# A pipelined transformer block on one core: the loop over pairs of blocks written out

## The diff under test

`run_blocks` calls the body 16 times with whole numbers instead of opening a loop. Each engine's program then holds 16 blocks one behind the other; every count and offset is a constant, and the arguments that leave out the front part in the last blocks are worked out from the block's number. `first` no longer has to ask whether the number is a register. The work of the engines and its order within each engine are the same.

```diff
         def run_blocks(body_of):
-            eng, body = body_of
-            body(0, 0)
-            body(1, 1)
-            with eng.Fori(1, blocks // 2 - 1) as j:
-                body(j * 2, 0)
-                body(j * 2 + 1, 1)
-            body(blocks - 2, 0, rows_left=False)
-            body(blocks - 1, 1, rows_left=False, front_left=False)
+            _, body = body_of
+            for b in range(blocks):
+                body(b, b % 2, rows_left=b < blocks - 2, front_left=b < blocks - 1)
 
         def first(b, n=1):
-            return isinstance(b, int) and b < n
+            return b < n
```

## What the kernel has to compute

```python
def reference(x, pe, attn_W, attn_b, Wg, W1, b1, W2, b2):
    h = pe[x]                                       # (32, 256, 128)
    h = h + attention(layernorm(h), attn_W, attn_b)
    return h + ffn(layernorm(h), Wg, W1, b1, W2, b2)

def ffn(x, Wg, W1, b1, W2, b2):
    probs = softmax(einsum('btd,de->bte', x, Wg))   # 8 experts
    top_p, _ = top_k(probs, 2)
    top_p = top_p / sum(top_p, axis=-1, keepdims=True)
    out = zeros_like(x)
    for i in range(2):
        w_in = x * top_p[..., i:i + 1]
        h = gelu(einsum('btd,edf->ebtf', w_in, W1) + b1[:, None, None, :], approximate=False)
        out = out + einsum('ebtf,efd->btd', h, W2) + sum(b2, axis=0)
    return out
```

## Where the time went without the edit

| | |
|---|---|
| time, median of three runs | 926.27 us (926.11 to 926.4) |
| the profiled execution's own time | 926.04 us |
| its span in the profile | 924.2 us |
| VectorE busy | 831.5 us (90%) |
| ScalarE busy | 705.5 us (76%) |
| GpSimd busy | 631.1 us (68%) |
| instruction queues | 50 packets, 0.50 MB |

### One profiled run, no edit

One profiled execution on the slowest core, in us unless ns is written; L12 is line 12 of the kernel. 1 busy time (PEld: TensorE's weight loads), 2 busy tenths in 40 slices (PEclk: granted clock), 3 DMA queues, 4 the chain that ended last, 5 costly groups with the idle time before them and its releaser, 6 DMA issues.

```text
span 924.2 us, 13187 instructions
## 1 busy us (share of the span) xinstructions
PE 894.4 (97%) x3502; PEld 602.0 (65%) x3502; DVE 831.5 (90%) x1261; ACT 705.5 (76%) x820; POOL 631.1 (68%) x607
## 2 busy tenths in 40 slices
PE   6679999999999999999999999999999999999998
PEld 4456666666666676665666666666666667666664
DVE  5789989999889999899989998899988999999996
ACT  2468878787877878687786888778787787887884
POOL 3448777776767877577674777668676787756755
PEclk9899999999999999999999999999999999999999
DMA  7744253543525354252543526254352535423351
GB/s 229 149 102 95 67 126 69 126 92 69 111 61 125 69 125 91 59 112 52 121 90 69 111 60 134 61 118 98 68 108 64 125 69 125 91 46 79 69 104 34
DMA packets 42964, 87.13 MB, mean 94 GB/s; under 512 B 11885, under 2 KB 22129, under 8 KB 42914
## 3 DMA queue, kind: packets, MB, share of 16 engines
q0 software_dynamic: 18752, 66.33, 35.0%
q1 hardware_dynamic: 24162, 20.30, 7.7%
HBM read 29.47 MB, written 6.82 MB: 39 GB/s over the span
## 4 chain that ended last, share of the span: by engine, by line
PE 86%; DVE 6%; issue 4%; POOL 1%; DMA 1%; ACT 1%; DVEq 0%; ACTq 0%; POOLq 0%
PE acc L888 33%; PE z L793 12%; PE z L795 12%; PE z L794 12%; PE acc L794 3%; PE acc L795 3%; DVE ring L683 3%; PE acc L793 3%; PE even L800 2%; PE odd L851 1%; DVE s_lo L595 1%; PE even L821 1%; PE odd L835 1%; DVE w_lo L595 1%; PE odd L836 1%
## 5 line engine op out<-in xcount | busy, mean ns | idle before, releaser
L494 ACT ACTIVATE ring<-ring,cols 128x1024 f32<-128x1024 f32 x512 | 572.6, 1144 | 166.6 <-DVE ring L683 166.4
L683 DVE TENSOR_TENSOR ring<-z,w_raw 128x1024 f32<-128x1024 f32 x512 | 602.1, 1214 | 53.3 <-PE z L795 21.0
L397 POOL TENSOR_TENSOR ring<-ring 128x512 f32<-128x512 f32 x320 | 443.3, 1430 | 209.3 <-ACT ring L494 127.0
L888 PE MATMUL acc<-ring,w_sb 128*128 128x512 f32 x768 | 392.1, 593 | 0.0
L793 PE MATMUL z<-x_hi,w_hi 128*128 128x512 f32 x512 | 335.7, 656 | 1.4 <-DVE w_lo L595 0.9
L795 PE MATMUL z<-x_hi,w_lo 128*128 128x512 f32 x512 | 203.1, 397 | 0.0
L794 PE MATMUL z<-x_lo,w_hi 128*128 128x512 f32 x512 | 203.0, 397 | 0.0
L888 PEld LDWEIGHTS acc<-ring,w_sb 128*128 128x128 f32 x768 | 145.1, 189 | 36.4 <-issue 2.4
L793 PEld LDWEIGHTS z<-x_hi,w_hi 128*128 128x128 f32 x512 | 97.7, 191 | 85.3 <-issue 58.7
L794 PEld LDWEIGHTS z<-x_lo,w_hi 128*128 128x128 f32 x512 | 98.0, 191 | 73.4 <-issue 69.5
L595 DVE TENSOR_TENSOR s_lo<-ring,s_hi 128x512 fp32r<-128x512 f32 x128 | 114.4, 893 | 7.8 <-ACT s_hi L462 7.8
(11 more groups left out here) (113 smaller groups left out, 562.1 us busy)
## 6 DMA issues: line engine op xcount, KB each, us to landing
ring<-ring POOLq DMA_DIRECT2D x96, 512.0 KB, 4.6
w_raw<-gate_by_token SPq DMA_DIRECT2D x15, 512.0 KB, 3.6
out_h<-w_raw SPq DMA_DIRECT2D x16, 256.0 KB, 2.3
row_q_k_v_by_id<-ring SPq DMA_DIRECT2D x5, 448.0 KB
w_raw<-in_L_ffn_W SPq DMA_DIRECT2D x1, 2048.0 KB, 8.3
rows<-row_q_k_v_by_id,ids_now POOLq DMA_INDIRECT x60, 4.1
ring<-in_L_tok_pe SPq DMA_DIRECT2D x2, 280.0 KB
row_q_k_v_by_id<-ring SPq DMA_DIRECT2D x5, 52.0 KB
```

Of the source, the lines that this page charges most:

```text
L397: pool.tensor_tensor(sum_slot(c), sum_slot(c), part_slot(c), ALU.add).then_inc(s_ok, 1)
L494: act.activation(both_slots(c), both_slots(c), ACT.Gelu, bias=b1_col[:, c:c + 1]).then_inc(g_ok, 1)
L683: dve.tensor_tensor(both_slots(c), both, gate_all[:, par], ALU.mult).then_inc(zs_ok, 1)
L888: mm = te.matmul(acc[par][:], w2_sb[:, c, :], sum_slot(c), **ends)
```

## Measured

Change in run time: -0.87%.

The written-out kernel takes 918.0 us (median, 917.84 to 918.84) against 926.19 us in the runs beside it: ratio 0.9913, 95% interval 0.9896 to 0.9931. It is faster by 8.2 us.

A forecast was written before the change was run, and what follows sets the result against it. TensorE, busy for 97% of the span, was taken to bound the kernel. 926.3 - 5.4 for five jumps = 920.9 us, put at 920.4 in case a mid-pass stop also goes; range 916.0 to 925.5.

The forecast's parts named there:

- a jump costs about 1 us, five times: Jumps backwards of the loop: two blocks take 108.81 us with one, 107.74 without; 1.07 us each, five removed, 5.4 us.
- The route to TensorE: Behind a jump VectorE issues nothing for 1.39 and 1.78 us; TensorE waits for free PSUM banks, hiding only part.
- The stop in the middle of a pass: A stop of 1.20 us at 422.96, not at a jump: let stay; if it also goes, 920.4 instead of 920.9 us.
- the loop's counts and offsets cost nothing: Offsets and waits worked out from the loop's register become constants; off TensorE's path, given nothing.
- the other side, 938 us: VectorE or TensorE runs dry fetching new code about once per block, 16 x 1.07 - 5.4 = 11.7 us more; slower 0.12.

## Looking back

### Why the prediction was right, and where it was not

The prediction was 920.4 us, faster, within 916.0 to 925.5; the kernel takes 918.0.

**The main cause.** The time before was lost through VectorE's loop. With VectorE's program alone written out, and the loop left in the four other engines, the kernel takes 917.66 us beside 926.55 before: the whole gain. With VectorE alone left in the loop it takes 924.65. Just behind each of the five jumps backwards VectorE issued nothing for 1.4 to 1.6 and again for about 1.8 us, which cost 4.60 us in all. In one block in the middle of a pass one instruction of VectorE's took 4.08 us where it took 1.40 in the written-out kernel, and that cost 3.92.

**The sum.** The forecast was a gain of 5.9 us: 5.4 for the jumps, and half a microsecond in case the stop in the middle of a pass went too. The traces show 4.60 and 3.92 us, less 0.57 us by which the kernel before was ahead at the end of block 0. So the jumps came out 0.8 us smaller and the stop 3.4 us larger than allowed for. Nearly half of the gain came from a stop that the prediction had let stay: that the time falls inside the range owes this part to the width of the range, not to the reasoning.

**That a jump costs about 1 us, five times: right.** I had it from the store times of blocks with a jump and without one, 1.07 us each and 5.4 together. Against the written-out kernel the blocks behind the jumps lost 0.87 to 0.99 us, 4.60 together. Most of the difference is the pace without a jump: I took 107.74 us for two blocks from the first pass, and two written-out blocks take 107.93.

**The route to TensorE: wrong.** I had TensorE waiting for free PSUM banks. The profile has only two such waits, 0.5 us together, and neither stands behind a jump. TensorE waited five times for ScalarE's copy of k, 2.0 us together, because ScalarE's program has gelus ahead of that copy, and these came late behind VectorE's scalings; smaller delays follow further on in the attention of the same block.

**The stop in the middle of a pass: the step that was mis-sized.** I read its 1.20 us in the chain of waits, let it stay, and gave its possible end half a microsecond. It was worth 3.92 us. The 1.20 us was only the last part of a VectorE stop in which the next scaling started 4.00 us after the start of the instruction ahead of it (1.32 us in the written-out kernel); that instruction itself lasted 4.08 us. TensorE then ran dry for 1.59 us, and after that ran at a granted clock of 0.54 and 0.60 for some 4 us, near the lower of its two levels, 1.2 GHz. A store-to-store time would have shown it: the block's neighbours differ by 3.9 us between passes (112.74 us for that pair of blocks, 108.8 to 108.9 for the others with a jump).

The stop stood in the same place in a second trace of the kernel before and cost 3.95 us. It was gone whenever VectorE was written out, but also when VectorE alone looped, so VectorE's loop by itself does not bring it about. No packet of instruction code came in near it. The instruction that lasted ended 0.56 us after the third of three adds on GpSimd. The same instruction takes longer than 1.2 us 187 times in the eight traces, each time ending 0.55 to 0.56 us after such an add, and near the end of the written-out kernel one takes 3.44 us. So VectorE was held up, as I read it, beside GpSimd's adds; no run moved those alone. Why it had to outlast three adds in that block, and one in the same place of the other blocks of the loop, is open.

**That the loop's counts and offsets cost nothing: right.** With VectorE alone looping over four blocks a pass, blocks between its jumps take the 53.97 us of the written-out kernel; with the four other engines looping over two, they take 53.96 or 53.97.

**That new code could run an engine dry in every block (the other side, 938 us): it didn't happen.** All blocks but the last take 53.97 us written out, and 58 packets of instruction code, 0.71 MB, came in where 50 packets, 0.50 MB, did before. The Trainium skill, "Runtime: NRT & Kernel Launch", section "Instruction fetch mechanics", says that code is streamed ahead of a straight program and that this is mostly hidden; the trace agrees.

**Why a jump stops VectorE and not TensorE.** In the loop over two blocks TensorE's matmuls in the first five chunks behind its jump begin within 0.01 us of those of the written-out kernel. With four blocks in a pass TensorE stops for 2.6 to 3.1 us at its jump: alone in such a loop it took 927.02 us, as slow as the kernel before, with two jumps in place of five. The queue that moves with TensorE's program read 35 packets of code in that loop, 28 for the program written out, and 11 for the loop over two blocks, of which none came between 245.9 and 822.5 us, where all five jumps stand. Two of the 35 came at each of TensorE's two stops, and three packets of the other queue came at each jump of the loop over two blocks, where VectorE stopped. So the body that is read again stops its engine, and the one that is still there doesn't. The same section of the Trainium skill says that a jump to code that is no longer held has to wait for a fetch, and gives TensorE room for 2,048 instructions and most other engines for 512. The packets agree with the first; no run here measured how much an engine holds.

**The price isn't one number.** Jumps of VectorE cost 0.86 to 1.17 us in most blocks, but 2.43 us at block 6 with VectorE alone looping over two blocks, and 2.60 with VectorE alone looping over four. There TensorE waited once more in the same block, 0.75 and 0.53 us for the gates. And the loss by the loop varied from run to run: the kernel before lay between 923.97 and 930.96 us in 19 runs.

### What to carry to other kernels

Read the pace of a repeated stage from store to store, with a jump and without one, for every pass: a stop that shows as a short wait in the chain may have cost three times as much behind it. Ask of each engine by itself whether its jump stops it; here only VectorE's program had to be written out, and the other four could have kept their loop of two blocks. A longer loop body isn't a step towards no loop: four blocks in a pass was as slow as two, because TensorE's body then began to be read again. And split a gain by its places before carrying it over: 3.92 us of this one hung on when one instruction met three of another engine, which another kernel need not have.

### What the runs showed of the hardware

- A jump backwards was free for TensorE with two blocks in the body and cost a stop of 2.6 to 3.1 us with four.
- After stops of 1.6 to 3.1 us TensorE's granted clock fell in some cases (0.54 and 0.60 after 1.59 us, 0.50 after 2.74 us). One of the two 3.1 us stops with four blocks in a pass for all engines cost 5.01 us, and the clock fell to 0.50 behind it; the other cost 3.37, and the clock stayed at 1.00.
- VectorE's stop at a jump comes in two parts, about 1.4 and 1.8 us, with one scaling issued between them. The scaling runs during the second part, so VectorE itself stands idle for about 1.8 and then 0.8 us.
- VectorE's `s_lo`, 0.69 us in the median, took up to 4.08 us beside adds on GpSimd, and each time that it took longer than 1.2 us it ended 0.55 to 0.56 us after one of them.
